# Target logit shares by a four-node lookup and per-edge selection instead of one-hot matmuls

## The edit

An edge's target is one of the four nodes that start at the first target of its partition. Per pair, two matmuls spread the first ids of the 128 partitions, VectorE compares them with the node number (`make_pick`), and two matmuls fetch the four nodes' shares for each partition. The shares of the four nodes are kept as four shifted copies of the table, each of three bf16 parts, made once in the first stage. VectorE then writes the first node's share to all 18 edges and overwrites it with three predicated copies. The low-byte rows, their loads and `make_onehot_t` are gone. Partitions whose 18 edges span more than four node numbers are looked for in the prologue with one more read and scan of the targets; they lead to the general path, as unsorted targets do. The inputs here have none.

```diff
+KS = 4
+            def spread(a):
+                if a.begins(1):
+                    pe.wait_ge(t_rows, NP * 2)
+                else:
+                    pe.wait_ge(ed_ready, a.n)
                 for u in range(2):
-                    pe.wait_ge(onehotT_ready, a.tile(u) + 1)
-                    for t in range(TE):
-                        mm = pe.matmul(bankB[:, 0:PARTS * SEG * TE]...[:, :, u * H:(u + 1) * H, t],
-                                       onehot_t[0:NT, u, t:WIN:TE], edst_parts[0:NT, :, a.tile(u) * H:(a.tile(u) + 1) * H],
-                                       start=True, stop=True)
+                    mm = pe.matmul(spread_firsts[:, u * P:(u + 1) * P], first_bf[:, u:u + 1].broadcast_to([P, P]), ident_bf[:, :],
+                                   start=True, stop=True)
+                mm.then_inc(spread_done, 1)
+
+            def shift():
+                for k in range(KS):
+                    mm = pe.matmul((bankY, bankH2)[k // 2][0:NT, (k % 2) * TILES * H:(k % 2 + 1) * TILES * H], ident[0:NT, k:k + NT],
+                                   edst[0:NT, :, :].rearrange("n a h -> n (a h)"), start=True, stop=True)
+                mm.then_inc(shifted, 1)
+
+            def to_segments(a):
+                if a.begins(1):
+                    pe.wait_ge(parts_ready, 1)
+                pe.wait_ge(pick_ready, a.n + 1)
+                for u in range(2):
+                    mm = pe.matmul(seg_parts.rearrange("p (u k h) -> p u k h", u=2, h=H)[:, u, :, :], pick[0:NT, u, :],
+                                   edst_parts[0:NT, :, :, a.tile(u) * H:(a.tile(u) + 1) * H].rearrange("n k r h -> n (k r) h"),
+                                   start=True, stop=True)
+                mm.then_inc(edge_done, 1)
...
                     if a is not None and s == plan.bounds:
                         turn_bounds(f, a)
-                        for _ in small:
-                            pass
+                        spread(a)
+                    if a is not None and s == plan.bounds + 2:
+                        to_segments(a)
...
             def place(a):
+                own.did(dve.tensor_copy(first_bf[:], here[:, :, 0]))
+                own.did(dve.tensor_tensor(nodes_of[:], here[:, :, 0:1].broadcast_to([P, 2, KS]),
+                                          iota[:, 0:KS].unsqueeze(1).broadcast_to([P, 2, KS]), ALU.add))
...
+            def make_pick(a):
+                dve.wait_ge(spread_done, a.n + 1)
+                dve.tensor_scalar(pick[0:NT].rearrange("n u e -> n (u e)"), spread_firsts[0:NT, :], node[0:NT, 0:1], None,
+                                  ALU.is_equal).then_inc(pick_ready, 1)
+
             def edge_sum(a):
-                dve.wait_ge(edge_done, a.n * 2 + 2)
-                dve.tensor_reduce(ed[:]..., bankB[:, 0:PARTS * SEG * TE]..., AX.X, ALU.add).then_inc(ed_ready, 1)
+                dve.wait_ge(edge_done, a.n + 1)
+                own.did(dve.tensor_tensor(masks, rel[:, a.par, :, :].unsqueeze(2).broadcast_to([P, 2, KS - 1, TE]),
+                                          nodes_of[:, :, 1:KS].unsqueeze(3).broadcast_to([P, 2, KS - 1, TE]), ALU.is_equal))
+                own.did(dve.tensor_reduce(seg_ed[:].rearrange("p u k h -> p (u k) h"),
+                                          seg_parts.rearrange("p (s r h) -> p s h r", r=PARTS, h=H), AX.X, ALU.add))
+                own.settle()
+                out = ed[:].rearrange("p (u h) t -> p u h t", u=2)
+                own.did(dve.tensor_copy(out, seg_ed[:, :, 0, :].unsqueeze(3).broadcast_to([P, 2, H, TE])))
+                for k in range(1, KS):
+                    own.settle()
+                    ins = dve.copy_predicated(out, masks[:, :, k - 1, :].bitcast(I32).unsqueeze(2).broadcast_to([P, 2, H, TE]),
+                                              seg_ed[:, :, k, :].unsqueeze(3).broadcast_to([P, 2, H, TE]))
+                    if k < KS - 1:
+                        own.did(ins)
+                ins.then_inc(ed_ready, 1)
-            def make_onehot_t(g, u):
-                ...
-                dve.tensor_scalar(onehot_t[0:NT, u, :], onehot_t[0:NT, u, :], node_low[0:NT, g.tile(u):g.tile(u) + 1], None,
-                                  ALU.is_equal).then_inc(onehotT_ready, 1)
...
             def body(f, g, a):                       # VectorE
-                    if run and a is not None and s in (0, 2):
-                        make_onehot_t(a, s // 2)
+                    if a is not None and s == plan.bounds + 1:
+                        make_pick(a)
```

More of the change, by code:

```diff
@@ L32 @@
 RING = 2
-LOW_AT = 12
+KS = 4
+REP = -(-(TE - 1) // (KS - 1))
 NORMS = 4
@@ L214, in gnn_ffn_kernel @@
         neg_fill = sb("neg_fill", [P, TE], I32)
-        ids_low = sb("ids_low", [P, TILES], BF16)
-        node_low = sb("node_low", [P, TILES])
-        pad_low = sb("pad_low", [P, TE], BF16)
+        ident_bf = sb("ident_bf", [P, P], BF16)
         w1 = sb("w1", [P, EX * KC, D])
@@ L229, in gnn_ffn_kernel @@
         edst = sb("edst", [P, TILES, H])
-        edst_parts = sb("edst_parts", [P, PARTS, TILES * H], BF16)
+        edst_parts = sb("edst_parts", [P, KS, PARTS, TILES * H], BF16)
         plan_i = sb("plan_i", [1, P + 1], I32)
@@ L236, in gnn_ffn_kernel @@
         msg_lo = sb("msg_lo", [P, TC, ROW], F32R)
-        onehot_t = sb("onehot_t", [P, 2, WIN], BF16)
+        pick = sb("pick", [P, 2, P], BF16)
+        first_bf = sb("first_bf", [P, 2], BF16)
+        nodes_of = sb("nodes_of", [P, 2, KS])
+        seg_ed = sb("seg_ed", [P, 2, KS, H])
         src_win = sb("src_win", [P, WINS, 2, TE], U32)
@@ L277, in gnn_ffn_kernel @@
         rel = bankC[:, 256:256 + RING * 2 * TE].rearrange("p (r u t) -> p r u t", r=RING, u=2)
+        spread_firsts = bankB[:, 0:2 * P]
+        seg_parts = bankB[:, 2 * P:2 * P + 2 * KS * PARTS * H]
+        masks = bankB[:, 352:352 + 2 * (KS - 1) * TE].rearrange("p (u k t) -> p u k t", u=2, k=KS - 1)
         bankE = [bank("bankE0"), bank("bankE1")]
@@ L293, in gnn_ffn_kernel @@
         t_stored = [sem(f"t_stored{i}") for i in range(FT)]
-        p_all, p_in, p_first, p_coarse, p_block, p_fetched, p_row, p_flag, p_ready = (
-            sem("p_all"), sem("p_in"), sem("p_first"), sem("p_coarse"), sem("p_block"), sem("p_fetched"), sem("p_row"),
+        p_all, p_in, p_far, p_first, p_coarse, p_block, p_fetched, p_row, p_flag, p_ready = (
+            sem("p_all"), sem("p_in"), sem("p_far"), sem("p_first"), sem("p_coarse"), sem("p_block"), sem("p_fetched"), sem("p_row"),
             sem("p_flag"), sem("p_ready"))
@@ L301, in gnn_ffn_kernel @@
         x_in = [sem("x_in0"), sem("x_in1")]
-        dst_low_in = [sem("dst_low_in0"), sem("dst_low_in1")]
-        win_first, low_first = sem("win_first"), sem("low_first")
-        low_ready, low_stored = sem("low_ready"), sem("low_stored")
+        win_first = sem("win_first")
         rows_in = [sem(f"rows_in{i}") for i in range(SLOTS)]
@@ L309, in gnn_ffn_kernel @@
             sem("runs_ready"), sem("runs_turned"), sem("carry_ready"), sem("carry_back"))
-        onehot_ready, onehotT_ready, edge_done, ed_ready, parts_ready = (
-            sem("onehot_ready"), sem("onehotT_ready"), sem("edge_done"), sem("ed_ready"), sem("parts_ready"))
+        onehot_ready, spread_done, pick_ready, edge_done, ed_ready, shifted, parts_ready = (
+            sem("onehot_ready"), sem("spread_done"), sem("pick_ready"), sem("edge_done"), sem("ed_ready"), sem("shifted"),
+            sem("parts_ready"))
         logit_ready, ex_ready, msg_ready, hi_ready, lo_ready, agg_done = (
@@ L365, in gnn_ffn_kernel @@
         bn_cols = xn[:].rearrange("p u d -> p (u d)")[:, 0:2 * 5 * EX * KC].rearrange("p (l k c) -> p l k c", l=2, k=5)
-        edst_rest = z[:].rearrange("p k c -> p (k c)")[:, 0:TILES * H]
-        low_i = ed[:].rearrange("p s t -> p (s t)")[:, 0:2 * TILES].bitcast(I32).rearrange("p (k a) -> p k a", k=2)
-        prep = onehot_t[:].rearrange("p u w -> p (u w)").bitcast(F32)
+        prep = w1[:].rearrange("p c n -> p (c n)")
+        edst_rest = prep[:, 0:2 * TILES * H].rearrange("p (k c) -> p k c", k=2)
+        rep_i = prep[:, 0:TILES * REP].bitcast(I32)
+        rep_ones = prep[:, TILES * REP:2 * TILES * REP]
         setup = gath[:].rearrange("p r t c -> p (r t c)")
@@ L383, in gnn_ffn_kernel @@
         scr = area(EB)
-        dst_and, dst_bf = prep[:, 0:EB].bitcast(I32), prep[:, EB:EB + EB // 2].bitcast(BF16)
+        dst_far = prep[:, 0:EB].bitcast(I32)
         iota_i = prep[:, 1280:1280 + NT].bitcast(I32)
@@ L395, in gnn_ffn_kernel @@
         blk_i = sb("blk_i", [P, 1], I32)
-        plan_cols = sb("plan_cols", [P, 5])
-        coarse, fine, startf, blkf, bad1 = (plan_cols[:, i:i + 1] for i in range(5))
+        plan_cols = sb("plan_cols", [P, 6])
+        coarse, fine, startf, blkf, bad1, bad2 = (plan_cols[:, i:i + 1] for i in range(6))
         first_dst = prep[:, 2048:2048 + J]
@@ L430, in window_here @@
                 eng.wait_ge(win_in[g.win], (g.n // WINS + (g.win > 0)) * PER_WIN)
```

(97 more changed lines are left out.)

16 lines of the change are left out of this document (removed).

## The program it belongs to

```python
ft = (feat @ W).reshape(n, H, OUT)                      # H = 4 heads
e_src = jnp.sum(ft * w_att_src, axis=-1, keepdims=True)
e_dst = jnp.sum(ft * w_att_dst, axis=-1, keepdims=True)
e = e_src[src] + e_dst[dst]
e = jnp.where(e >= 0, e, NEG_SLOPE * e)
emax = jax.ops.segment_max(e, dst, num_segments=n)
ex = jnp.exp(e - emax[dst])
denom = jax.ops.segment_sum(ex, dst, num_segments=n)
m = ft[src] * (ex / denom[dst] * dist)
out = jax.ops.segment_sum(m, dst, num_segments=n)
# then x = x + out, a layer norm, and per expert: three matmuls, gated and summed
```

## Baseline

| | before |
|---|---|
| median of 3 runs | 1561.15 us (1560.37 to 1562.82) |
| span of the profiled execution | 1556.4 us |
| TensorE busy | 1485.0 us (95%) |
| VectorE busy | 1231.7 us (79%) |
| ScalarE busy | 742.2 us (48%) |
| GpSimd busy | 1063.0 us (68%) |
| chain that ended last: TensorE, VectorE, DMA | 82%, 9%, 3% |
| moved by DMA | 187.50 MB, mean 120 GB/s |

### One profiled run, no edit

The page is one execution under the profiler, slowest core; times in us unless marked ns, Lnnn a source line. Parts: engine busy times, 40 slices in busy tenths (PEclk is TensorE's granted clock), DMA queues, the critical chain, the costliest instruction groups (busy, mean ns, idle before and its releaser), DMA issues.

```text
span 1556.4 us, 24165 instructions
## 1 busy us (share of the span) xinstructions
PE 1485.0 (95%) x8478; PEld 1298.3 (83%) x8478; DVE 1231.7 (79%) x2302; ACT 742.2 (48%) x1293; POOL 1063.0 (68%) x951
## 2 busy tenths in 40 slices
PE   6928999999999999999999999999999999999998
PEld 4727888878888888888888888888888888888887
DVE  7746787887788888878888888888888888888751
ACT  3500444444455555545555555554555555555543
POOL 4176767777778777777777877777777787787000
PEclk9959999999999999999999999999999999999999
DMA  8776344353543444353344444434334444443000
GB/s 239 203 233 192 110 137 124 106 141 94 144 121 111 122 126 127 103 142 108 103 135 118 112 119 118 128 106 137 108 107 134 119 111 119 129 111 91 18 7 8
DMA packets 106070, 187.50 MB, mean 120 GB/s; under 512 B 38357, under 2 KB 70490, under 8 KB 105919
## 3 DMA queue, kind: packets, MB, share of 16 engines
q0 software_dynamic: 44688, 123.13, 28.5%
q1 hardware_dynamic: 60701, 62.29, 13.9%
q10 hardware_dynamic: 560, 0.52, 0.1%
HBM read 172.72 MB, written 14.42 MB: 120 GB/s over the span
## 4 chain that ended last, share of the span: by engine, by line
PE 82%; DVE 9%; DMA 3%; issue 2%; ACT 2%; POOL 1%; SPq 0%; DVEq 0%; ACTq 0%
PE bankH L831 39%; PE bankY L860 21%; PE bankE L783 5%; PE bankE L784 5%; PE bankB L761 3%; PE bankE L776 2%; DVE gath L1431 1%; POOL gath L675 1%; DVE msg_lo L1437 1%; ACT h L1030 1%; DMA table<-gath 1%; PE bankA L808 1%; DVE x L1506 1%; DMA gath<-table,src_win 1%; PE bankA L799 1%
## 5 line engine op out<-in xcount | busy, mean ns | idle before, releaser
L675 POOL DMA_INDIRECT gath<-table,src_win x900 | 1042.5, 1158 | 336.0 <-issue 245.2
L1030 ACT ACTIVATE h<-bankH,bn_shift,bn_scale 128x250 f32<-128x250 f32 x800 | 400.9, 552 | 314.9 <-PE bankH L831 314.7
L831 PE MATMUL bankH<-h,w 128*128 128x250 f32 x1600 | 380.5, 380 | 2.8 <-ACT h L1030 2.1
L860 PE MATMUL bankY<-wo,h 128*125 128x256 f32 x1600 | 378.4, 379 | 1.1 <-DVE x L1506 1.1
L831 PE MATMUL bankH<-xT,w 128*128 128x250 f32 x1600 | 370.9, 374 | 0.3 <-ACT h L1030 0.3
L860 PEld LDWEIGHTS bankY<-wo,h 128*125 128x125 f32 x1600 | 296.1, 187 | 43.2 <-issue 1.4
L831 PEld LDWEIGHTS bankH<-h,w 128*128 128x128 f32 x1600 | 295.6, 191 | 43.4 <-issue 9.6
L831 PEld LDWEIGHTS bankH<-xT,w 128*128 128x128 f32 x1600 | 296.7, 190 | 32.2 <-ACT h L1030 0.4
L1437 DVE TENSOR_TENSOR msg_lo<-gath,msg_hi 128x2340 fp32r<-128x2340 f32 x90 | 234.3, 2603 | 88.0 <-ACT msg_hi L1002 88.0
L1002 ACT ACTIVATE msg_hi<-gath 128x2340 fp32r<-128x2340 f32 x90 | 193.8, 2154 | 217.0 <-PE bankE L784 192.0
L1506 DVE SCALAR_TENSOR_TENSOR x<-bankY,gate,x 125x256 f32<-125x256 f32 x400 | 173.9, 476 | 116.7 <-PE bankY L860 116.1
(11 more groups left out here) (190 smaller groups left out, 1027.6 us busy)
## 6 DMA issues: line engine op xcount, KB each, us to landing
onehot_t<-dst_low SPq DMA_DIRECT2D x48, 576.0 KB, 5.9
gath<-table,src_win POOLq DMA_INDIRECT x900, 2.9
x_res<-in_x SPq DMA_DIRECT2D x25, 250.0 KB
out<-x SPq DMA_DIRECT2D x25, 250.0 KB
table<-gath SPq DMA_DIRECT2D x25, 227.5 KB
w<-in_L_ffn_W SPq DMA_DIRECT2D x8, 512.0 KB
gath<-in_x SPq DMA_DIRECT2D x5, 672.0 KB
wo<-in_L_ffn_Wo SPq DMA_DIRECT2D x4, 512.0 KB
```

What stands on the lines that cost most here:

```text
L675: pool.indirect_dma_start(gath[:, g.slot(u), t, :], None, table, bass.IndirectOffsetOnAxis(src_win[:, g.win, u, t:t + 1], 0)).then_inc(row ...
L831: mm = pe.matmul(target[:, hc * 2 * NT:(hc + 1) * 2 * NT], weights[:, e * KC + c, hc * P:(hc + 1) * P], operand(c), start=(c == 0), stop=( ...
L860: mm = pe.matmul(bankY[0:NT, u * D:(u + 1) * D], h2[:, e % 2, c, u, :], wo[:, e * KC + c, :], start=(c == 0), stop=(c == KC - 1))
L1030: ins = act.activation(target[:, e % 2, hc, :, :].rearrange("p u n -> p (u n)"), source[:, hc * 2 * NT:(hc + 1) * 2 * NT], ACT.Relu, bias= ...
```

## Measured

Change in run time: -2.4%.

The changed kernel takes 1521.24 us (median of 4 runs, 1521.17 to 1523.59); the kernel before took 1560.76 us beside it (4 runs, 1560.12 to 1562.82). The ratio is 0.9755, with a 95% interval of 0.9742 to 0.9767: 38 to 39 us faster.

The account below looks back on a forecast made before the run. The prediction took TensorE to bound the kernel. Savings of 31 us in 18 steady pairs and 5 us in five earlier ones, with a prologue 0 to 1 us worse, gave 1561.15 - 35 = 1526 us, between 1515 and 1540.

Parts of the forecast that it names:

- TensorE bounds the kernel and the block stands whole on the chain: Steady pairs: TensorE busy 1,485 of 1,556 us; the 36 lookup matmuls take 2.19 us a pair with nothing overlapping.
- The four new matmuls cost 0.22 and 0.15 us, so TensorE saves 1.85 us: Lookup block: two spreading matmuls at most 0.22 us, two 48-column ones about 0.15 us; TensorE saves about 1.85 us a pair.
- The sum with its copies costs about 1.7 us: VectorE at the start of a pair: six dependent small operations, at 0.34 us or less each, about 1.7 us.
- The scans end 0.4 us later, they had a slack of 0.28 us, and TensorE waits 0.1 us: Start of a pair: VectorE's scans end 0.4 us later, against 0.28 us slack before TensorE turns them; new wait about 0.1 us.
- Net 1.7 us in 18 steady pairs: Steady loop pairs: 1.7 us saved in each of 18, 31 us in all.
- In five earlier pairs the chain runs through VectorE and the gathers, so 1 us each: Five loop pairs before the steady ones: VectorE and gathers on the chain, 1 us saved each, 5 us in all.
- The prologue is 0 to 1 us worse: Prologue: gains a second scan of targets, loses low-byte rows and two 576 KB broadcast loads; 0 to 1 us worse.
- The strongest way to the other side, copies of over 1 us each: VectorE's predicated copies over 1 us each; TensorE and message loop wait over 2.1 us a pair; about 1567 us; slower: 0.04.

## Review

### Why the prediction was right, and where it was not

The forecast was 1526 us, between 1515 and 1540; the time is 1521.24 us, against 1560.76 before. The main cause is that a block of 36 narrow matmuls, 2.19 us of TensorE's time with nothing beside it, has become four matmuls of 0.16 us together in each of 23 pairs of tiles. With a block of the same shape put back into the changed kernel, a pair that kept its clock grew from 54.03 to 56.3 us. In the kernel before, the same matmuls could not have given much by themselves: with 34 of the 36 left out and VectorE's masks kept, the time fell by 15 us only. The masks had to go too, and the forecast did not see that.

- "TensorE bounds the kernel and the block stands whole on the chain": right. A steady pair fell from 55.6 to 54.0 us.
- "The four new matmuls cost 0.22 and 0.15 us, so TensorE saves 1.85 us": mis-sized by little. They take 0.11 and 0.05 us on the chain, and TensorE saves 2.03 us.
- "The sum with its copies costs about 1.7 us": right, 1.67 us.
- "The scans end 0.4 us later, they had a slack of 0.28 us, and TensorE waits 0.1 us": this step failed, in each of its terms.
  - How late the scans end: about 0.65 us. Even by the forecast's own terms, 1.7 - 0.60 - 0.81, it would have been 0.3 us and not 0.4. Measured, the sum grew by 1.15 us (0.52 to 1.67), the deleted mask gave back only 0.36 of its 0.81 us, and the steps behind gave 0.13. The mask had filled the gap in which VectorE waits for ScalarE's exponential, and 0.28 us of the gap is now idle.
  - The slack: 0.05 us. The forecast set the scans' end in the timeline, 788.93, against the transpose in the chain of waits, 789.21. In the timeline the transpose starts at 789.04, and in the changed kernel it starts 0.06 us after the scans' end, so of the 0.11 us only 0.05 were free.
  - What TensorE loses: the transpose starts 0.61 us later. In the chain 0.42 us of this is a wait, and 0.17 us more stands at the transpose, which has no matmul running ahead of it.
  - With the sum moved into the gap the kernel took 1514.85 us, and the wait was gone, though not the 0.17 us. Without the three predicated copies it took 1511.31 us, its pair was 0.58 us shorter, and both were gone.
- "Net 1.7 us in 18 steady pairs": 1.6 us in each of 17. That it came so close is partly luck: the late scans cost 0.59 us instead of 0.1, but TensorE saved 0.18 us more than forecast, and the message matmuls lost 0.21 us of waiting that the forecast did not count.
- "In five earlier pairs the chain runs through VectorE and the gathers, so 1 us each": this failed as well. They gave 9.8 us, 2 us each. The chain of the kernel before does run through VectorE in a part of these pairs, but the block of 2.18 to 2.19 us stands whole on it in all five. About 1.7 us of the 9.8 is one fall of TensorE's clock in the kernel before, where eight matmuls took 3.18 instead of 1.94 us and the eight after them 2.37 instead of 1.89. It came behind a stop of 2.90 us and a block, and with 34 of the 36 matmuls left out, or the predicated copies, the clock fell in the same part of the run too (346.7 and 347.3 us), with no such block there. So this share is luck.
- "The prologue is 0 to 1 us worse": 1.5 us. The second scan of the targets adds two operations of 1.03 us to VectorE; whether they are the cause was not tried.
- Not in the forecast at all: GpSimd, which gathers the source rows, 36 gathers a pair. The kernel before with 34 of 36 lookup matmuls left out, and its masks kept, took 1545.64 us, though TensorE had 48 us less to do (34 matmuls of 61 ns in 23 pairs). Its pair of 54.5 us is the 36 gathers at 1.21 us and 0.30 us of issue, and VectorE waited for late rows. A gather that meets a mask takes 1.24 us at the median instead of 0.95. With the low-byte loads left out too, but the masks kept, it took 1543.18 us; with such loads added to the changed kernel, 1521.12 us. With masks and loads both left out it took 1510.01 us. So the loads do nothing, and keeping the masks costs 33 of the 50 us that this last kernel gains on the kernel before: they hold up GpSimd's gathers until GpSimd sets the pace. In the kernel before GpSimd had slack: between 560 and 1380 us it waited 41.5 us for TensorE, of which 16 us is the usual issue time; in the kernel with few matmuls these waits were 2.4 us, all of it issue time.

The strongest way to the other side, copies of over 1 us each, did not come: each takes 0.32 us.

### What to carry to other kernels

Before a block is taken off the engine that bounds the loop, add up what the next engine needs for one turn of the loop: here GpSimd's gathers needed 53 to 55 us of a pair of 55.6, and how much depended on what VectorE did meanwhile. Read a slack from two times of the same view: the chain and the timeline differed here by 0.17 us on one matmul, more than the slack itself. An operation that is deleted may have been filling a wait; look at what stood on both sides of it, and put other work of the same engine into the gap, as moving the sum did for 6 us.

### What the runs showed of the hardware

Some of VectorE's operations lengthen GpSimd's indirect gathers, most of which take 0.95 us: to 3.37 us when they start just inside a 2.60 us subtraction with both operands in SBUF, and to 1.33 us beside a 0.81 us bf16 comparison in SBUF. The product of gathered rows with weights in PSUM, 2.55 us long, leaves the gathers at 0.95 us. The Trainium skill, page "SBUF — State Buffer", section "Who interferes with whom", says that VectorE and GpSimd share a port pair, that an instruction of VectorE with two SBUF inputs contends with a GpSimd instruction that reads SBUF, and that one with at most one SBUF input outside the two-port modes does not. By that rule the subtraction should hold up a gather, which reads its indices from SBUF, and the product should not; the trace agrees, with 3.37 and 0.95 us.

TensorE's clock can fall while TensorE is busy without a gap: with the 36 matmuls of 12 columns put back into the changed kernel, TensorE was busy 2.60 of 2.60 us in the stretch with the block, had last stood still 14.7 us before the fall, and in the 4.8 us behind the block the granted clock was 0.64. It cost 1.7 to 2 us each time, in ten of 17 steady pairs of that kernel, and came in no steady pair of the kernel before, with its block, or after.
